# Gate logits with the gate's weights held in the array, four chunks in four column groups, and constant rows loaded whole

## The edit

The gate's weights are now the stationary operand, padded with zeros to 32 columns. After each group of four chunks, four matmuls of 512 moving tokens each write the logits, transposed, to the four 32-row strips of one PSUM bank. ScalarE copies the bank to SBUF, and four transposes of 128x128 turn it back into a bank that holds tokens on partitions, each logit row 32 words wide with 8 used. The turning back of a group comes after the second chunk of the next one, and that of the last group at the end. Routing adds the gate's bias in four operations, one for each bank, where it had one. The stacks' constant rows come from arrays in DRAM that already hold the repetition over the heads, so each row of a stack is one contiguous piece, and 10 such loads become 6.

```diff
-        "c_stair_q": stair_q.astype(bf), "c_stair_k": stair_k.astype(bf),
-        "c_off_q": off_q.astype(bf), "c_off_k": off_k.astype(bf),
-        "c_minus": -np.ones((3, S), bf),
+        "c_stair_q": np.concatenate([np.tile(stair_q, (1, H)), np.tile(off_q, (1, H))], axis=1).astype(bf),
+        "c_stair_k": np.concatenate([np.tile(stair_k, (1, H)), np.tile(off_k, (1, H))], axis=1).astype(bf),
+        "c_minus": -np.ones((3, H * S), bf),
...
-                        cst(both_blocks(q_st[i], 0, PROD), c["c_stair_q"][:, None, :].to_broadcast([PROD, H, S]))
-                        cst(both_blocks(k_st[i], 0, PROD), c["c_stair_k"][:, None, :].to_broadcast([PROD, H, S]))
-                        cst(off_block(q_st[i], 0, PROD), c["c_off_q"][:, None, :].to_broadcast([PROD, H, P]))
-                        cst(off_block(k_st[i], 0, PROD), c["c_off_k"][:, None, :].to_broadcast([PROD, H, P]))
-                        cst(both_blocks(k_st[i], MAXROW, ROWS), c["c_minus"][:, None, :].to_broadcast([3, H, S]))
+                        cst(q_st[i][0:PROD, :], c["c_stair_q"])
+                        cst(k_st[i][0:PROD, :], c["c_stair_k"])
+                        cst(k_st[i][MAXROW:ROWS, 0:H * S], c["c_minus"])
...
-                    def gate(k):
-                        pe.wait_ge(xT_done, k + 1)
-                        for t in range(k * CH, (k + 1) * CH):
-                            last = nc.tensor.matmul(ps_l[:, t, :], xnT[:, LEAD + t * P:LEAD + (t + 1) * P], gw[:], start=True, stop=True,
-                                                    skip_group_check=True)
+                    def gate(g):
+                        pe.wait_ge(xT_done, (g + 1) * GC)
+                        if g >= 2:
+                            pe.wait_ge(lgT_done, g - 1)
+                        for j in range(GC):
+                            first = LEAD + (g * GC + j) * CH * P
+                            last = nc.tensor.matmul(ps_g[g % 2][j * GATE:(j + 1) * GATE, :], gw[:], xnT[:, first:first + CH * P],
+                                                    start=True, stop=True, skip_group_check=True)
+                        last.then_inc(gate_ps, 1)
+
+                    def turn_back(g):
+                        pe.wait_ge(lgT_done, g + 1)
+                        for t in range(CH):
+                            last = nc.tensor.transpose(ps_l[g][:, t, :, :].rearrange("p k w -> p (k w)"),
+                                                       lg_T[g % 2][:, t * P:(t + 1) * P], ident[:])
                         last.then_inc(lg_ps, 1)
 
                     turn(0)
                     for k in range(NCH):
                         if k + 1 < NCH:
                             turn(k + 1)
-                        gate(k)
+                        if k % GC == GC - 1:
+                            gate(k // GC)
+                        if k % GC == 1 and k > GC:
+                            turn_back(k // GC - 1)
+                    turn_back(NG - 1)
...
+                    def logits_out(g):
+                        act.wait_ge(gate_ps, g + 1)
+                        if g >= 2:
+                            act.wait_ge(lg_ps, g - 1)
+                        nc.scalar.activation(lg_T[g % 2][:], ps_g[g % 2][:], ACT.Copy).then_inc(lgT_done, 1)
...
-                dve.wait_ge(lg_ps, NT // 4)
-                nc.vector.tensor_tensor(logits, ps_l, gb_row[:, None, :].to_broadcast(per_tile), ALU.add).then_inc(route, one())
+                dve.wait_ge(lg_ps, len(ps_l))
+                for g, banked in enumerate(ps_l):
+                    nc.vector.tensor_tensor(logits[:, g * 16:(g + 1) * 16, :].rearrange("p (k t) e -> p k t e", t=4),
+                                            banked[:, :, :, 0:NEXP].rearrange("p t k e -> p k t e"),
+                                            gb_row[:, None, None, :].to_broadcast([P, 4, 4, NEXP]), ALU.add).then_inc(route, one())
```

More of the change, by code:

```diff
@@ L52 @@
 LEAD = NEAR - 1
+GATE = 32
 W2 = FFN
@@ L60 @@
 ROWS = MAXROW + 3
-NCST = 10 + 1 + 2 * (2 + NEAR) + 2 + 2
+NCST = 6 + 1 + 2 * (2 + NEAR) + 2 + 2
 NCOL = 1 + 2 + 1
 NBIAS = NCOL + 1 + NEAR + 4 + 1
-R_SHIFTED, R_CHOSEN, R_POS, R_ALL = 3, 19, 40, 47
+R_SHIFTED, R_CHOSEN, R_POS, R_ALL = 6, 22, 43, 50
 def both_blocks(st, a, b, h0=0, h1=H):
@@ L194, in program @@
         ctx_banks = turned.enter_context(nc.psum_tensor("ps_ctx", [P, 1024], F32))
-        ps_l = exp_banks[:, 0:NT * NEXP].rearrange("p (t e) -> p t e", e=NEXP)
+        ps_l = [b[:, i * 512:(i + 1) * 512].rearrange("p (t k w) -> p t k w", t=CH, w=GATE) for b in (exp_banks, ctx_banks)
+                for i in range(2)]
         bias_done = sem("bias_done")
@@ L214, in program @@
             eps = sb0("eps", [P, 1])
-            gw = sb0("gw", [P, NEXP])
+            gw = sb0("gw", [P, GATE])
+            lg_T = [sb0(f"lg_T{i}", [P, CH * P]) for i in range(2)]
             xn_chunk = [sb0(f"xn_chunk{i}", [P, CH, E]) for i in range(4)]
+            ps_g = [c0.enter_context(nc.psum_tensor(f"ps_g{i}", [P, CH * P], F32)) for i in range(2)]
             ps_t = [c0.enter_context(nc.psum_tensor(f"ps_t{i}", [P, CH * P], F32)) for i in range(2)]
@@ L229, in program @@
             eps_done = sem("eps_done")
+            gw_zero = sem("gw_zero")
+            gate_ps = sem("gate_ps")
+            lgT_done = sem("lgT_done")
             xn_done = sem("xn_done")
@@ L279, in _ @@
                 def _(dve):
+                    nc.vector.memset(gw[:], 0.0).then_inc(gw_zero, 1)
                     nc.vector.memset(eps[:], EPS).then_inc(eps_done, 1)
@@ L370, in _ @@
                     act.dma_start(ident[:], c["c_ident"]).then_inc(turn_in, 16)
-                    act.dma_start(gw[:], gate_w).then_inc(turn_in, 16)
+                    act.wait_ge(gw_zero, 1)
+                    act.dma_start(gw[:, 0:NEXP], gate_w).then_inc(turn_in, 16)
                     act.dma_start(gb_row, gate_b[None, :].to_broadcast([P, NEXP])).then_inc(wt_in, 16)
@@ L393, in _ @@
                         for k in range(g * GC, (g + 1) * GC):
+                            if k == g * GC + 1 and g > 0:
+                                logits_out(g - 1)
                             act.wait_ge(tr_done, k + 1)
@@ L396, in _ @@
                         ).then_inc(xT_done, 1)
+                    logits_out(NG - 1)
                     act.wait_ge(dest_in, 32)
```

## The computation

```python
xn = _layernorm(x, axis=-1)                       # x: 32 x 256 x 128 f32
s = attention(xn, ...)                            # 16 heads of 8, causal, relative positions
probs = jax.nn.softmax(xt @ gate_w + gate_b, -1)  # xt: xn as 8192 x 128, gate_w: 128 x 8
_, idx = jax.lax.top_k(probs, 2)                  # two of eight experts for each token
mask = (one_hot(idx).sum(axis=1) > 0)
h1 = relu(einsum('th,ehf->etf', xt, w1) + b1)
out_e = einsum('etf,efh->eth', h1, w2) + b2
g = silu(einsum('eth,te->th', out_e, mask))
x = x + s * g
```

## Baseline

| what | us |
|---|---|
| time, median of 3 runs | 945.52 |
| the profiled execution's own time | 946.02 |
| its span | 944.2 |
| TensorE busy in the span | 820.4 |
| VectorE busy in the span | 663.6 |
| gate matmuls (line 358), busy, all in the first stage | 27.5 |
| VectorE waiting for writes of xn_dram in the first stage | 13.2 |

### One profiled run, no edit

One profiled execution on the slowest core, in us unless ns is written; L12 is line 12 of the kernel. 1 busy time (PEld: TensorE's weight loads), 2 busy tenths in 40 slices (PEclk: granted clock), 3 DMA queues, 4 the chain that ended last, 5 costly groups with the idle time before them and its releaser, 6 DMA issues. The chain is left out here.

```text
span 944.2 us, 21277 instructions
## 1 busy us (share of the span) xinstructions
PE 820.4 (87%) x7624; PEld 661.8 (70%) x7624; DVE 663.6 (70%) x1391; ACT 500.4 (53%) x918; POOL 555.8 (59%) x834
## 2 busy tenths in 40 slices
PE   2785799999999999999999899869999999999910
PEld 2784566676677677776766676549999999999910
DVE  6548877888888788888887888625555555555538
ACT  1134377777777678777877676623333333333312
POOL 1513377777777677777777776614555555555520
PEclk9999699999999899999999999979999999999965
DMA  8936366676766656776767667676222222222169
GB/s 239 184 102 132 89 141 170 148 178 150 175 155 171 151 133 169 153 175 152 179 148 179 149 163 194 131 203 195 70 75 71 69 76 71 71 74 71 45 252 298
DMA packets 189959, 135.80 MB, mean 144 GB/s; under 512 B 69528, under 2 KB 169144, under 8 KB 189856
## 3 DMA queue, kind: packets, MB, share of 16 engines
q1 hardware_dynamic: 127200, 86.63, 37.2%
q10 hardware_dynamic: 51904, 25.79, 10.8%
q0 software_dynamic: 10752, 22.03, 8.4%
HBM read 80.96 MB, written 52.24 MB: 141 GB/s over the span
## 5 line engine op out<-in xcount | busy, mean ns | idle before, releaser
L993 DVE TENSOR_REDUCE far_top<-ps_max 128x4 f32<-128x1024 f32 (+1 forms) x192 | 234.5, 1222 | 39.2 <-PE ps_max L1195 31.6
L725 ACT ACTIVATE probs<-ps_exp 128x1024 f32<-128x1024 f32 x192 | 196.7, 1024 | 109.1 <-PE ps_exp L1217 64.9
L1433 POOL DMA_INDIRECT outputs_dram<-y_sb,slots x142 | 148.7, 1047 | 134.8 <-DVE y_sb L1528 109.7
L695 POOL DMA_INDIRECT slots_dram<-stage,stage_pos x128 | 125.7, 982 | 59.6 <-issue 53.1
L1469 PEld LDWEIGHTS ps_y<-w_cur,hT 128*128 128x128 f32 x1136 | 137.8, 192 | 3.6
L1469 PE MATMUL ps_y<-w_cur,hT 128*128 128x128 f32 x1136 | 138.1, 275 | 0.0
L1457 PE MATMUL ps_h<-xT,w_cur 128*128 128x256 f32 x568 | 136.6, 384 | 0.0
L1457 PEld LDWEIGHTS ps_h<-xT,w_cur 128*128 128x128 f32 x568 | 103.8, 193 | 11.9 <-ACT xT L1484 0.4
L1491 ACT ACTIVATE hT<-ps_h,w_cur 128x256 f32<-128x256 f32 x142 | 59.6, 470 | 99.0 <-PE ps_h L1457 99.0
L657 POOL TENSOR_TENSOR pv_near<-near_v,p_near 128x144 f32<-128x144 f32 x192 | 78.6, 442 | 32.1 <-ACT p_near L802 31.7
L1521 DVE TENSOR_SCALAR hT<-ps_h,w_cur 128x256 f32<-128x256 f32 x142 | 62.2, 480 | 36.9 <-PE ps_h L1457 36.8
(11 more groups left out here) (160 smaller groups left out, 1441.9 us busy)
## 6 DMA issues: line engine op xcount, KB each, us to landing
parts_dram<-parts ACTq DMA_DIRECT2D x64, 384.0 KB, 6.4
q_st<-parts_dram SPq DMA_DIRECT2D x64, 192.0 KB
k_st<-parts_dram SPq DMA_DIRECT2D x64, 192.0 KB
slots<-slots_dram SPq DMA_DIRECT2D x71, 129.0 KB, 2.2
stage<-xn_dram SPq DMA_DIRECT2D x64, 128.0 KB, 2.4
q_st<-parts_dram SPq DMA_DIRECT2D x64, 96.0 KB
k_st<-parts_dram SPq DMA_DIRECT2D x64, 96.0 KB
xn_dram<-xn_chunk SPq DMA_DIRECT2D x16, 256.0 KB, 6.0
```

Source lines behind the costliest of these rows:

```text
L695: nc.gpsimd.indirect_dma_start(xd, bass.IndirectOffsetOnAxis(ap=stage_pos[:, t, s:s + 1], axis=0), stage[:, s, t, :], None).then_inc(scatt ...
L725: nc.scalar.activation(probs[s][:], ps_exp[:], ACT.Exp, scale=RS).then_inc(exp_done, 1)
L993: nc.vector.tensor_reduce(far_top[:, t, w * g:w * g + w], ps_max[:].rearrange("p (h k) -> p h k", h=w), AX.X, ALU.max).then_inc(max_rd, 1)
L1433: nc.gpsimd.indirect_dma_start(yd, bass.IndirectOffsetOnAxis(ap=slots[u][:, t, E:].bitcast(U32), axis=0), y_sb[u][:, t, :], None).then_inc ...
```

## Measured

The kernel needs nearly the same time, 0.48% less.

The changed kernel took 943.77 us, the median of 20 runs, against 947.03 us for the kernel before in as many: a ratio of 0.9952 with a 95% interval of 0.993 to 0.9973, about 4.5 us less. The ratio leaves out one of the twenty runs, of 949.48 us, as a slow one, so it says a little more than the two medians, which lie 3.3 us apart. The profiled execution took 937.84 us, its span 936.0 us; that is 6 us under the median, so what this one profile shows as gained is more than a typical execution gains.

The account below looks back on a forecast made before the run. The first stage was taken as bound by DMA until about 52 us, then by TensorE; savings of 5 (tail) + 4 (constants) - 0.5 (routing) = 8.5 us, rounded down to 8, gave 937.5 us, range 932 to 942.5.

Parts of the forecast that it names:

- The tail: First stage after VectorE's last chunk: transposes, copies, gate, turning back and hand-overs take 5 us instead of 10, 5 saved.
- matmuls in four column groups run at once: Gate on TensorE: four column-group matmuls overlap, so a group of 512 columns costs about 1 us.
- The constants: First-stage constant loads: contiguous rows save a quarter of 21 us of DMA, so VectorE ends about 4 us earlier.
- The way to a slower kernel: First stage: long constant pieces delay chunk writes beyond 6 us, VectorE's extra waiting exceeds the tail's 5 us; about 948 us.
- What ends earlier in the first stage comes off the total: First stage, ending at a barrier at about 66.4 us: any earlier end shortens the total, later stages being unchanged.
- The clock: Follow-up experiments' rival: TensorE, idler in the first stage, drops to half clock, and this gives the gain back later.
- The sum: Whole kernel: 5 (tail) + 4 (constants) - 0.5 (routing) = 8.5 us saved, rounded down to 8.
- 5 less 0.5: Tail's 5 us saved in the first stage, less about 0.5 us for four additions in routing instead of one.

Follow-up runs that it names:

- pieces of a quarter: Changed kernel with each stack's constant rows loaded in four 3 KB pieces instead of one of 12 KB; one execution, 940.14 us beside 948.37 for the kernel before.
- the second occasion: The follow-up experiments' runs: the unedited changed kernel measured again, beside 26 runs of the kernel before, at 0.9916 (0.9883 to 0.995).

## Review

### Why the prediction was wrong, and what in it was right

**Main cause of the outcome.** The kernel is 0.5% to 0.8% faster because the gate's new form takes TensorE's work off the first stage. A chunk cost TensorE 2.46 us, 1.6 to 1.8 of them for the gate; the gate's matmuls were busy 27.5 us in all and are now 6.0, plus 2.7 for turning back. With the gate's new form alone the kernel stood at 0.9919 (0.989 to 0.9948) of the kernel before; with the whole constant rows alone at 0.9985 (0.9955 to 1.0014); with both, on the same chip, at 0.9916 (0.9883 to 0.995). With both, and the old matmuls of ten of the sixteen chunks done as well, it stood at 0.9999 (0.9967 to 1.0032).

**The tail: right.** I said that what follows VectorE's last chunk would shrink from nearly 10 us to 5. It measured 10.1 and 11.7 us in two profiles of the kernel before, and 5.7, 5.3 and 4.5 us in the two profiles of the changed kernel and with the gate's new form alone. The claim that matmuls in four column groups run at once held too. The size held where it mattered: the last group of 512 columns, which stands in the tail, took 1.07 us, and I had said about 1. Not every group did: the four of the changed kernel's first profile took 1.93, 1.94, 1.06 and 1.07 us. The granted clock alone doesn't sort them, as it was 1.00 in the first of these and 0.50 in the second; the cause of the longer form is open. The Trainium skill, "TensorEngine Tiling (Array Packing)", section "Theoretical Speedup", gives a factor of up to 4 for a dimension of 32 or less. No run here did these matmuls without the column groups, so the speedup isn't measured; what the trace shows is overlap. The 32 records of 832 ns are 26.6 us one by one and were busy 6.0 together, a factor of 4.4, and the old gate's 128 records of 345 ns, in one whole array, already overlapped by a factor of 1.6.

**The constants: wrong, and this is the step that failed.** I said that contiguous rows would save a quarter of the constants' 21 us of DMA, that VectorE would end 4 us earlier for it, and that this would add to the 5 us of the tail. The DMA saving was larger than said (21.0 us to 12.4), but the 4 us did not come in the time: the gate's new form alone stood at 0.9919 and with the whole rows as well at 0.9916, 0.3 us apart where I had added 4. Each of the two intervals is about 3 us wide to either side, so a smaller gain isn't excluded. In the first stage VectorE did end earlier, but only together with the new gate: its last chunk was ready 33.2 and 36.1 us after its first tile in the two profiles of the changed kernel, against 39.5 and 38.2 in the kernel before and 39.1 with the new gate alone, and 40.1 with the whole rows and the old gate. Two things stand in place of the step. First, the pieces of 12 KB made some chunk writes land late: VectorE's waits became few and long, up to 4.9 us with the whole rows alone and up to 5.7 us in the changed kernel. They add up to 12.3 us in the former and to 7.8 and 10.7 in the latter, against 13.2 and 11.8 before; with pieces of a quarter, in one execution, none was above 1.4 us (4.4 us in all). Second, with the old gate TensorE could not catch up the chunks that came late, at 2.46 us each, and with the whole rows alone the first stage ended at 70.2 us, where the kernel before had 66.7 and 67.0. Only the new gate let an earlier VectorE count, and then by 1.4 us in one execution and 5.1 in the other (stage ends of 59.3 and 55.5 against 60.7 with the new gate alone). The Trainium skill, "DMA: Bandwidth & Descriptors", section "Queues, rings and completion order", says that each DMA engine takes its queues in turn and drains a whole packet of one before it goes to the next. The runs fit that, since the same bytes in 1,568 of the profile's packets where there were 928 had no long wait; the order in which an engine served the two queues was not looked at.

**The way to a slower kernel named a mechanism that is there, at a smaller size.** I had said that long pieces would hold up the chunk writes. Single writes were held up, by up to 5.7 us, while the median write landed in 2.5 us instead of 6.0. It took part of the constants' gain in the first stage; it never outweighed the tail.

**What ends earlier in the first stage comes off the total: not shown to fail, nor exact.** The first stage ended 11.2 us earlier in one profile and 7.4 in the other than in the first profile of the kernel before, and the spans were 8.2 and 5.9 us shorter; against the second profile of the kernel before it was 11.5 and 7.7 us earlier, and the spans were 10.9 and 8.6 us shorter. Behind the first stage the kernel before took 877.5 and 879.9 us, the changed kernel 880.5 and 879.0. I had expected a constant there, and it scatters by more than that from one profile to the next. A single place can mislead. In both profiles of the changed kernel the 15th block of attention took 20 us, with one VectorE operation of 3.4 us instead of 0.48, where the kernel before has 15.7 and 16.4; but the kernel before had lost time in the blocks ahead, so that blocks 13 to 15 together took 51.9 us in both profiles of the changed kernel and 51.4 and 49.3 in those of the kernel before.

**The clock is not what gave the gain back.** In the changed kernel TensorE waits more in the first stage (32.1 us for VectorE, 25.5 before), and its granted clock falls to half there (0.50, or 1.2 GHz, between 35 and 45 us) and is low again at the start of attention. From the end of the first stage to the first exponential the mean clock was 0.60 and 0.56 of full (2.4 GHz) and the stretch took 44.5 and 44.7 us; in a second profile of the kernel before it was 1.00 and the stretch took 44.5. So the clock of that stretch costs at most 1 us.

**The sum.** I forecast 937.5 us, 8 less than 945.5. Eight less is what the runs on the second occasion showed (0.9916), but not by the forecast's way: there the gate's new form alone gave 7.7 us (4.9 to 10.4) where the sum had 5 less 0.5, and the constants next to nothing. The twenty runs showed 4.5 us (2.6 to 6.6), which is the sum without the constants' term. That it fits so closely is partly luck, since the two occasions differ by nearly as much as the term itself. The twenty runs' own level was higher on both sides, 947.03 before and 943.77 after, and this put another 1.5 us between forecast and measurement.

**Open.** Which size is the kernel's own, 4.5 or 8 us, stays open, and so does how much earlier the first stage ends in a typical execution, as only the two profiled ones show it. Why a single VectorE operation now and then lasts 2 to 4 us was not settled either. Five profiles with the new gate took 881.5 us behind the first stage in the mean, three with the old one 877.3, and the two sets overlap. Over all eight the stretch tends to be longer where the first stage ended earlier, from 886.2 us behind an end at 52.2 to 874.5 behind an end at 70.2. A part of what the first stage gains may thus be lost later; no run separates this from scatter.

### What to carry to other kernels

64 matmuls with 8 moving columns each, on 128x128 weights of their own, cost 27.5 us and their weight loads, which overlap them, 29.1. With the small operand stationary in 32 columns and four of them side by side, they became 6.0 and 0.7 us, at the price of one copy and four transposes for each group of four chunks. Before counting a faster supplier as a gain, look whether the consumer could take its work sooner: here, with TensorE still at 2.46 us per chunk, shorter constant loads gave no measurable time (0.9985, 0.9955 to 1.0014). When one load shares the DMA engines with writes on which someone waits, look at the longest wait, and not only at the median landing: with fewer and longer pieces the load's share fell from 21.0 to 12.4 us and the median landing from 6.0 to 2.5, while the longest wait grew from 3.1 and 4.0 us to 4.0 and 5.7. One profile is one execution: the stretch that the change doesn't touch took 874.5 to 886.2 us in eight of them, more than the whole effect.

### What the runs showed of the hardware

Single VectorE operations lasted far longer than their kind. This is VectorE's timeline of the changed kernel, in its first profile, and of its second one:

```profile
327.16 0.26 DVE L1010 TENSOR_REDUCE near_top<-s_near 128x32 f32<-128x96 f32 x1
...
327.34 3.37 DVE L1001 SCALAR_TENSOR_TENSOR prod<-qk,rel_col 128x256 f32<-128x256 f32 x1
```

```profile
330.74 0.26 DVE L1007 TENSOR_TENSOR s_near<-ps_x,near_mask 128x96 f32<-128x96 f32 x1 [0.84 <-PE ps_x L1198]
331.21 3.38 DVE L1001 SCALAR_TENSOR_TENSOR prod<-qk,rel_col 128x256 f32<-128x256 f32 x1
```

It is the same operation of the same block both times, with a median of 0.48 us. One more long operation, of 2.1 to 3.7 us, lies in the same block of attention (the 27th) in all eight profiles, whatever the kernel, though it isn't the same operation in all of them. So these are tied to a place in the program and not to chance alone. In the window of 327 to 331 us of the changed kernel's first profile, which holds the long operation, the DMA rows have one packet on an instruction queue:

```profile
q8 instruction: 1, 0.02, 1.5%
```

The second one has it too, between 331 and 335 us. But so has the first profile of the kernel before, between 331 and 335 us, without a long operation there, and each of the three profiles has 62 such packets in its span. So the coincidence says little, and no run tried the cause.
